# Turning x and h2 without TensorE, and the state space product in banks of its own after the second third of the feed-forward

### Which function is being tuned?

```python
h = _L0_tok_ref(log_dt, x, B, inv_A_real, A_imag, 1024)   # S4D kernel: x (64,128,64,2) -> h (64,128,1024)
h = concatenate([cls_tok, h], axis=1)                     # 129 rows of 1024 for each of 64 batches
h = h + _L0_attn_ref(_layernorm(h), ...)                  # long convolution along the last axis, and D * u
h = h + _L0_ffn_ref(_layernorm(h), ...)                   # 1024x1024 product, router with sparsemax, 8 rank-16 experts
```

### What does the change do?

- `x` comes from memory already laid out by state index, with its swapped copy, 1 KB per partition; ScalarE copies it to `p_x` (`x_to_psum`) in place of `swap` and the transposes of TensorE.
- `h2` is cut in halves by ScalarE, turned by a DMA and put together by ScalarE in `h2_t`, as `h1` is; its high and low part are then made from `h2_t`.
- The state space product writes `p_b` and stands after the second third of the feed-forward.
- `waves` moves ahead of `take_h1` on ScalarE; `u`'s low part moves to the end of the step on GpSimd; the low part of `h2` is the last work of a step on VectorE.

The diff, cut to its core:

```diff
 # SyncE
+            def turn_h2(t):
+
+                sp.wait_ge(S["h2cut"], t + 1)
+                sp.sem_inc(S["h2go"], 1)
+                sp.dma_start_transpose(h2_turned[:, :, :], h2_halves).then_inc(S["h2turn"], 16)
...
                 if more:
-                    sp.wait_ge(S["x_t"], t + 1)
-                    load_x(t + 3, 1 - par)
+                    sp.wait_ge(S["x_ps"], t + 2)
+                    load_x(t + 4, par)
+                if not (isinstance(t, int) and t == TILES):
+                    turn_h2(t + 1)
                 if not (isinstance(t, int) and t + 2 > TILES):
                     turn_h1(t + 2)
 # TensorE
-                if nxt:
-                    pe.sem_inc(S["x_go"], 1)
-                    for h in range(TH):
-                        pe.transpose(p_x[:, h * C:(h + 1) * C], x_in[:, prv, h, :], ident[0:C, 0:C])
-                        last = pe.transpose(p_x[:, (TH + h) * C:(TH + h + 1) * C], x_swap[:, prv, h, :], ident[0:C, 0:C])
-                    last.then_inc(S["x_t"], 1)
...
                 if feed:
+                    pe.wait_ge(S["h2hi"], t)
+                    pe.wait_ge(S["h2lo"], t)
                     feed_forward(t, prv, 0, n)
-                if cur:
-                    pe.wait_ge(S["h2_s"], 2 * t + 2)
-                    for k in range(NB):
-                        last = pe.transpose(p_b[:, k * P:(k + 1) * P], h2[:, k * P:(k + 1) * P], ident)
-                    last.then_inc(S["h2T"], 1)
+                if feed:
+                    feed_forward(t, prv, 1, n)
                 if nxt:
...
-                        last = three(pe, p_a[:, h * 512:(h + 1) * 512], q_hi[:, h, :], q_lo[:, h, :], *g_of, True, True)
+                        last = three(pe, p_b[:, h * 512:(h + 1) * 512], q_hi[:, h, :], q_lo[:, h, :], *g_of, True, True)
                     last.then_inc(S["h1T"], 1)
                 if feed:
-                    feed_forward(t, prv, 1, n)
                     pe.wait_ge(S["gated"], t)
 # ScalarE, a step
                 if nxt:
                     high_g(t + 1)
+                if cur:
+                    act.wait_ge(S["h2_s"], 2 * t + 2)
+                    if feed:
+                        act.wait_ge(S["h2lo"], t)
+                    act.activation(h2_halves.rearrange("p (r l) -> p r l", r=2), halves_of(h2[:, :]), ACT.Copy).then_inc(S["h2cut"], 1)
                 if n is None or n < TILES - 1:
-                    if feed:
-                        act.wait_ge(S["x_t"], t)
-                    act.wait_ge(S[f"ld_x{par}"], 16 * (turn + 2))
-                    swap(par)
-                if cur:
-                    act.wait_ge(S["h2T"], t + 1)
-                    act.activation(h2_hi[:, par, :, :].rearrange("p k c -> p (k c)"), p_b[:, :], ACT.Copy).then_inc(S["h2hi"], 1)
+                    waves(t + 2)
                 if nxt:
-                    take_h1(t + 1)
+                    take_h1(t + 1, p_b)
                 if feed:
                     act.wait_ge(S["hwT"], t)
                     if n is None or n >= 2:
                         act.wait_ge(S["o_mm"], NC * (t - 1))
                     act.activation(hw_hi[:, :], p_x[:, 0:P], ACT.Copy).then_inc(S["hw_split"], 1)
+                if nxt:
+                    part_h1(t + 1)
+                    high_u(t + 1)
+                if cur:
+                    act.wait_ge(S["h2turn"], 16 * (t + 1))
+                    act.activation(halves_of(flat_t(h2_t)), h2_turned[:, :, :].rearrange("p (r k) c -> p r (k c)", r=2), ACT.Copy)\
+                        .then_inc(S["h2_t"], 1)
+                    act.wait_ge(S["h2_t"], t + 1)
+                    act.activation(h2_hi[:, par, :, :], h2_t[:, :, :], ACT.Copy).then_inc(S["h2hi"], 1)
                 if n is None or n < TILES - 1:
-                    waves(t + 2)
                     high_q(t + 2)
-                if nxt:
-                    high_u(t + 1)
+                    act.wait_ge(S["g_prod"], t + 1)
+                    if feed:
+                        act.wait_ge(S["hw_split"], 2 * t)
+                    x_to_psum(t + 2, par, turn + 1)
 # GpSimd, a step
-                if cur:
-                    pool.wait_ge(S["u_hi_s"], t + 1)
-                    pool.tensor_tensor(u_lo, u, u_hi.bitcast(F32), ALU.subtract).then_inc(S["u_split"], 1)
...
                 if n is None or n < TILES - 1:
                     make_powers(t + 2, par)
-                    make_q(par)
+                    make_q(t + 2, par)
                 if nxt:
                     make_u(t + 1)
+                    low_u(t + 1)
 # VectorE, a step
                 if n is None or n < TILES - 1:
                     phases(t + 2)
-                if cur:
-                    dve.wait_ge(S["h2hi"], t + 1)
-                    dve.tensor_tensor(h2_lo[:, par, :, :].rearrange("p k c -> p (k c)"), p_b[:, :],
-                                      h2_hi[:, par, :, :].rearrange("p k c -> p (k c)").bitcast(F32), sub).then_inc(S["h2lo"], 1)
                 if nxt:
                     low_h1(t + 1)
...
+                if feed:
                     for c in range(NC):
                         dve.wait_ge(S["o_mm"], NC * (t - 1) + 1 + c)
                         finish(prv, c).then_inc(S["fin"], 1)
+                if cur:
+                    dve.wait_ge(S["h2hi"], t + 1)
+                    dve.tensor_tensor(h2_lo[:, par, :, :], h2_t[:, :, :], h2_hi[:, par, :, :].bitcast(F32), sub)\
+                        .then_inc(S["h2lo"], 1)
```

More of the change, by code:

```diff
@@ L109, in build @@
         powers = sb("powers", [P, 2 * PW])
-        x_in = sb("x_in", [C, 2, TH, P])
-        x_swap = sb("x_swap", [C, 2, TH, P])
+        x_in = sb("x_in", [P, 2, 2 * TH * C])
         turn_f, turn_l, turn_k = (sb(n, [P, TH, PW]) for n in ("turn_f", "turn_l", "turn_k"))
@@ L123, in build @@
         h1, h2 = sb("h1", [P, L]), sb("h2", [P, L])
+        h2_t, h2_turned = sb("h2_t", [P, NB, P]), sb("h2_turned", [P, 2 * NB, P], U16)
         h1_halves, h1_turned = sb("h1_halves", [P, 2, L], U16), sb("h1_turned", [P, 2 * NB, P], U16)
@@ L154, in build @@
                  "w_mean w_cent w_tr w_hi_s w_lo_s r_tr r_evac ar_mean ar_cent ar_done "
-                 "angles waves turn_low power_done x_sw x_t g_prod g_done g_hi_s g_split q_done q_hi_s q_split "
-                 "h1T h1_t h1hi h1lo x_go h1cut h1go h1turn h1_sb mvar1 rs1 y_mm h2_s h2T h2hi h2lo mvar2 rs2 h2b "
+                 "angles waves turn_low power_done x_ps g_prod g_done g_hi_s g_split q_done q_hi_s q_split "
+                 "h1T h1_t h1hi h1lo h1cut h1go h1turn h1_sb mvar1 rs1 y_mm h2_s h2cut h2go h2turn h2_t h2hi h2lo mvar2 rs2 h2b "
                  "ar_mm base0 gated hwT hw_split u_done u_hi_s u_split t_sum_s0 t_sum_s t_sum_hi_s t_sum_done ld_bias o_mm fin").split()
@@ L197, in build @@
         k_rows = hw[0:NB, :]
-        x_rows = a["x"].rearrange("c h n r -> c h (n r)")
+        x_tiles = a["x"].rearrange("p t k h c -> p t (k h c)")
         def heads(t):
@@ L207, in halves_of, with by_head_psum, flat_t @@
             return words.bitcast(U16).rearrange("p (l r) -> p r l", r=2)
-        by_head_psum = p_a[:, :].rearrange("p (h a c) -> p h a c", h=TH, a=NB)
+        def by_head_psum(bank):
+            return bank[:, :].rearrange("p (h a c) -> p h a c", h=TH, a=NB)
+        def flat_t(t):
+            return t[:, :, :].rearrange("p k c -> p (k c)")
+        h2_halves = flat_t(h2_t).bitcast(U16)
+        x_psum = p_x[:, 0:2 * TH * C]
         def by_head(t):
@@ L324, in _ @@
             for t in (1, 2):
-                load(x_in[:, t % 2, :, :], x_rows[:, TH * (t - 1):TH * t, :], f"ld_x{t % 2}")
+                load(x_in[:, t % 2, :], x_tiles[:, t - 1, :], f"ld_x{t % 2}")
             sp.wait_ge(S["s4_sum"], 1)
@@ L346, in load_x @@
             def load_x(t, par):
-                load(x_in[:, par, :, :], x_rows[:, bass.ds(TH * (t - 1), TH), :], f"ld_x{par}")
+                load(x_in[:, par, :], x_tiles[:, bass.ds(t - 1, 1), :].rearrange("p t f -> p (t f)"), f"ld_x{par}")
             def store(t, par):
@@ L359, in turn_h1 @@
                     .then_inc(S["h1turn"], 16)
+            def turn_h2(t):
+                sp.wait_ge(S["h2cut"], t + 1)
+                sp.sem_inc(S["h2go"], 1)
+                sp.dma_start_transpose(h2_turned[:, :, :], h2_halves).then_inc(S["h2turn"], 16)
             turn_h1(0)
-            sp.wait_ge(S["x_t"], 1)
+            sp.wait_ge(S["x_ps"], 1)
             load_x(3, 1)
+            turn_h2(0)
             turn_h1(1)
+            sp.wait_ge(S["x_ps"], 2)
+            load_x(4, 0)
+            turn_h2(1)
             turn_h1(2)
@@ L380, in _ @@
             for t in range(TILES - 3, TILES + 1):
-                turn(t, t % 2, t + 3 <= TILES)
+                turn(t, t % 2, t + 4 <= TILES)
             sp.wait_ge(S["stored0"], 16 + 32 * (TILES // 2))
@@ L492, in step @@
                 prv = 1 - par
-                if nxt:
-                    pe.wait_ge(S["x_sw"], t + 1)
-                    if feed:
```

(60 more changed lines are left out.)

### What did one profiled run look like?

How to read it: one execution, slowest core, us unless ns; L and a number is a source line. 1 busy time by engine, 2 the same in 40 slices (tenths; PEclk the granted TensorE clock), 3 DMA queues, 4 the chain that set the end, 5 groups by cost and what they waited for, 6 DMA issues and landing times.

```text
span 1595.8 us, 27216 instructions
## 1 busy us (share of the span) xinstructions
PE 1530.8 (96%) x9314; PEld 1457.1 (91%) x9314; DVE 1218.7 (76%) x2514; ACT 694.2 (44%) x825; POOL 967.4 (61%) x1209
## 2 busy tenths in 40 slices
PE   2669999999999999999999999999999999999998
PEld 1559999999999999999999999999999999999998
DVE  5767787777778777877787778777877877787774
ACT  2544444444444444434443444444444444443440
POOL 1466666666666666666666666666666666666650
PEclk9979999999999999999999999999999999999999
DMA  4312212221222221122212221222122222112211
GB/s 94 96 31 49 44 43 56 48 47 44 56 43 46 50 56 41 43 56 56 41 43 56 56 41 43 56 50 46 43 56 43 47 50 56 41 43 56 56 40 40
DMA packets 163380, 79.82 MB, mean 50 GB/s; under 512 B 148818, under 2 KB 153307, under 8 KB 163364
## 3 DMA queue, kind: packets, MB, share of 16 engines
q1 hardware_dynamic: 163364, 79.61, 22.7%
HBM read 11.69 MB, written 33.82 MB: 29 GB/s over the span
## 4 chain that ended last, share of the span: by engine, by line
PE 93%; DVE 3%; ACT 2%; DMA 1%; issue 0%; POOL 0%; SPq 0%; DVEq 0%; POOLq 0%
PE p_f L388 19%; PE p_f L389 19%; PE p_f L390 19%; PE p_a L388 9%; PE p_a L389 8%; PE p_a L390 8%; PE p_b L531 4%; PE p_a L409 2%; PE p_x L505 1%; PE p_x L389 1%; PE p_x L388 1%; PE p_x L390 1%; DMA g_b<-in_k_half 1%; PE p_x L506 0%; PE p_x L543 0%
## 5 line engine op out<-in xcount | busy, mean ns | idle before, releaser
L388 PE MATMUL p_f<-wa_hi,h_hi 128*128 128x386 f32 (+1 forms) x1560 | 535.8, 343 | 0.0
L390 PE MATMUL p_f<-wa_hi,h_lo 128*128 128x386 f32 (+1 forms) x1560 | 529.7, 340 | 0.0
L389 PE MATMUL p_f<-wa_lo,h_hi 128*128 128x386 f32 (+1 forms) x1560 | 529.4, 339 | 0.0
L388 PEld LDWEIGHTS p_f<-wa_hi,h_hi 128*128 128x128 f32 x1560 | 293.7, 188 | 4.9
L389 PEld LDWEIGHTS p_f<-wa_lo,h_hi 128*128 128x128 f32 x1560 | 295.0, 189 | 2.8
L390 PEld LDWEIGHTS p_f<-wa_hi,h_lo 128*128 128x128 f32 x1560 | 294.2, 189 | 0.0
L782 POOL TENSOR_TENSOR power<-wave,size 128x128 f32<-128x128 f32 x64 | 68.6, 1073 | 287.0 <-ACT wave L591 287.0
L842 POOL TENSOR_TENSOR h_bias<-h,biases 128x1024 f32<-128x1024 f32 x65 | 155.1, 2386 | 93.1 <-DVE h L1129 93.1
L692 ACT ACTIVATE h_hi<-p_b 128x1024 fp32r<-128x1024 f32 x65 | 66.8, 1027 | 299.6 <-PE p_b L531 299.6
L827 POOL TENSOR_TENSOR g_a<-g_a,g_b 128x1024 f32<-128x1024 f32 x64 | 153.1, 2392 | 62.5 <-DVE g_b L1063 62.5
L1085 DVE SCALAR_TENSOR_TENSOR res<-p_f,rstd,res 128x250 f32<-128x250 f32 x65 | 31.1, 478 | 192.1 <-PE p_f L390 192.1
(11 more groups left out here) (176 smaller groups left out, 3252.0 us busy)
## 6 DMA issues: line engine op xcount, KB each, us to landing
out<-res SPq DMA_DIRECT2D x129, 256.0 KB, 3.1
res<-in_L_ffn_W_base SPq DMA_DIRECT2D x8, 512.0 KB, 3.4
x_in<-in_x SPq DMA_DIRECT2D x64, 64.0 KB, 2.6
h_turned<-h_halves SPq DMA_TRANSPOSE x65, 4.3
biases<-in_L_ffn_lora_A SPq DMA_DIRECT2D x8, 64.0 KB, 3.0
h<-in_L_ffn_lora_B SPq DMA_DIRECT2D x1, 512.0 KB
h_t<-kpad SPq DMA_DIRECT2D x1, 512.0 KB, 4.8
biases<-in_L_ffn_b_base SPq DMA_DIRECT2D x1, 512.0 KB, 3.2
```

What stands on the lines that cost most here:

```text
L388: pe.matmul(o, x_hi, y_hi, start=start, stop=False)
L389: pe.matmul(o, x_hi, y_lo, start=False, stop=False)
L390: return pe.matmul(o, x_lo, y_hi, start=False, stop=stop)
```

### What were the times without the change?

| what | before |
|---|---|
| median of 3 runs | 1599.88 us (1598.55 to 1600.21) |
| the profiled execution, its time and its span | 1597.78 us, 1595.8 us |
| busy, share of the span | PE 96%, DVE 76%, POOL 61%, ACT 44% |
| chain that ended last | PE 93%, DVE 3%, ACT 2% |
| mean granted TensorE clock | 0.99 of full speed |
| busy on the transposes of x and x_swap, 800 to 900 us | 1.6 and 1.4 us, 8 instructions each, 4 tiles |
| ScalarE `h_hi<-p_b` (the high part of h2, tile of 128x1024) | 1027 ns each |
| ScalarE `h_hi<-h_t` (the same from SBUF, for h1) | 1061 ns each |
| VectorE `h_lo<-p_b,h_hi` (the low part of h2) | 1218 ns each |
| ScalarE `wave<-angle` | 303 ns each |
| ScalarE `t_hi<-q_b` (the high part of u) | 417 ns each |

### What was predicted before the run?

TensorE bounded the kernel before; after the change a ring through VectorE, ScalarE and GpSimd would, at 26.0 us a turn, some 3.1 us longer over about 62 steps, adding some 190 us: 1790 us, range 1725 to 1835 (8 in 10).

### What happened to the run time?

The kernel now needs 14.7% more time.

The changed kernel took 1834.87 us (median of 4 runs, 1833.28 to 1835.23) beside 1600.05 us for the kernel before (1598.55 to 1600.57): a ratio of 1.1467, with a 95% interval of 1.1448 to 1.1487. That is slower, as forecast, and 45 us above the predicted 1790 us: it lies only 0.1 us inside the range of 1725 to 1835 us.

What follows compares the result with a forecast made beforehand.

Steps and rivals of the forecast that it cites:

- the ring: Closed loop of waits through VectorE, ScalarE and GpSimd within one step; claimed 26.0 us a turn; slower had chance 0.89.
- products to the end of the phases: VectorE's part, from the products of the coefficients to the phases, less 0.7 us waiting for TensorE; claimed 15.2 us.
- waves with hand-overs: Waves released by VectorE's phases, with the hand-overs between engines; claimed 0.6 us.
- powers, q and u on GpSimd: GpSimd's work after the waves, from 816.16 to 821.03; claimed 4.9 us.
- u's high part, h2 put together, its high and low part: ScalarE and VectorE after u: 0.4, 2.55, 1.06 and 1.2 us, with hand-overs of 0.2.
- the 3.1 us: Claimed lengthening of a step, 26.0 us against a step of before; about 62 of 65 steps, some 190 us added.
- the idle time at the gated values: TensorE idling about 4 us a step, some of it ahead of the transpose of the gated values.
- cheap by itself: ScalarE's new copies and the second DMA transpose a step: said to fit beside the ring and cost little.
- TensorE's own pace: Step by TensorE alone without the transposes of h2 and x: some 21.3 us, 1.3 to 1.8 us less.
- Had no ring closed: Rival: a wait met a step earlier breaks or shortens the ring, TensorE keeps pace, about 1515 us; faster had chance 0.09.

### Why the prediction of a slower kernel was right

**The main cause.** The change closes a ring of in-order waits through three engines, 26.7 us long, where TensorE, which had kept the pace, needed 23.0 us a step in the mean before the change. VectorE's phases release the waves on ScalarE; the waves release the powers, q and u on GpSimd; u's high part stands on ScalarE ahead of the building of h2; h2's high part releases its low part, which ends VectorE's step ahead of the next products, and those lead to the next phases. With the work unchanged and only ScalarE's order altered (the waves moved behind the copies of h1, and u's high part to the end of the step), the kernel took 1563.3 us in place of 1834.87 us. So the order on ScalarE explains the whole loss against the kernel before and more; the other changes (TensorE's order and banks, the new copies, the second DMA transpose, the new places on GpSimd and VectorE) were all still in that kernel. With u's high part alone moved the kernel took 1717.52 us. Whether the ring could be cut as well at its links on VectorE or GpSimd was not tried.

**The sum.** I had put one turn of the ring at 26.0 us, and it measured 26.7. The terms, forecast and measured in us:

| term | forecast | measured |
|---|---|---|
| products to the end of the phases | 15.2 | 15.8 (914.27 to 930.10) |
| waves with hand-overs | 0.6 | 0.5 (930.10 to 930.62) |
| powers, q and u on GpSimd | 4.9 | 5.2 (903.91 to 909.12) |
| u's high part, h2 put together, its high and low part | 5.4 | 5.1 (909.15 to 914.27) |

The terms as I listed them come to 26.1 us, and with 22.8 us for a step of before that would have been 3.3 us more a step and not 3.1. But 22.8 us was one step, and the short kind: the steps of before take turns, and two of them run from the products at 798.85 to those at 844.78, 22.97 us each.

```profile
844.78 1.23 DVE L1063 TENSOR_TENSOR g_a<-p_x,uw 128x1024 f32<-128x1024 f32 x1 [0.21 <-issue]
```

So the 3.1 us was right for the listed terms by luck. Measured it was 26.71 less 22.97, 3.7 us a step, and 62 steps of that make 232 of the 235 us lost.

The first term, 0.6 us too short, was the one that was mis-sized, and it makes most of the 45 us (some 39 over 62 steps). I took it from the step before, less 0.7 us of waiting for TensorE. But the last part of h2 (two instructions of 128x512) does not move ahead with that wait gone: in both kernels the pair ends 1.2 us behind GpSimd's low part of the coefficients (807.26 and 808.46 before, 922.63 and 923.84 after). The pair took 2.51 us before and 3.26 us after, when it began 0.75 us earlier against the same end. The distance of 1.2 us is the same in the kernels with one and with both moves on ScalarE (917.38 behind 916.17, and 906.35 behind 905.14). That the pair is held up by GpSimd's instruction is read from these times; no run moved that instruction.

The term of GpSimd came out near by luck: of its parts, the powers took 0.47 us where I had taken 1.14 from before, and a part of q 1.61 us in place of 0.62.

**TensorE's wait and clock are effects.** The trace after shows it idle 2.7 us ahead of the product of u and at half clock for the 3.5 us that follow. I had not foreseen that wait for the coefficients; I expected the idle time at the gated values. With u's product in another bank this wait was gone, TensorE idled ahead of the gated values instead, and the kernel took 1832.26 us: the same. The half clock came with the idle time (0.53 of full speed for 2.9 us behind the new wait), so no run shows the 26.7 us ring with TensorE at full clock; that the clock costs nothing there is read from the chain of waits, in which TensorE has 2%. With u's high part alone moved the mean clock was 0.99, and the period was the 24.9 us that the shorter ring gave beforehand.

**The added work is not the main cost.** Two copies of 128x2048 halves and a DMA transpose a step came onto ScalarE and the queue; ScalarE's busy time rose from 694.2 to 951.1 us. I had called that cheap by itself, though my sum of the ring had the copy that puts h2 together in it. With all of it kept and u's high part alone moved the kernel took 1717.52 us, with the waves moved as well 1563.3 us. That copy takes 2.5 of the ring's 26.7 us, so the added work costs something where it stands in the ring; what it costs by itself was not measured.

**What the missing transposes are worth.** I put TensorE's own pace at some 21.3 us a step. With the waves and u's high part both moved, and u's product in another bank, TensorE is busy 21.6 us a step, 1.3 us less than in the kernel before (I had forecast 1.3 to 1.8), and the kernel took 1558.0 us against 1597.62 us. Had no ring closed I would have forecast 1515 us; the chain of that run (PE 47%, DVE 21%, ACT 14%, POOL 10%) and the 0.3 to 1.1 us that TensorE waits for the gated values say that a way through VectorE still ends last in part of the steps. By that run's timeline this is a longer ring over two steps, from the state space product (ended at 905.24) by h1, the waves and u to the gates of the next step (TensorE goes on with them at 928.28, 23.0 us later), and from the gates (905.59) by TensorE to the end of a state space product (927.2, 21.6 us later). The two make 44.7 us, twice the mean period of 22.33. That reading fits the times, but it is argued and was not tried.

**The waves ahead of h1.** I had counted only the waves' length in the ring and not asked what their new place does. With the waves late and u's high part left where it was the kernel took 1979.95 us, so within the ring the early waves were a gain of 145 us; with u's high part out of the way first, the late waves took it from 1717.52 to 1563.3 us. The same move has opposite signs, by whether the waves still release something that h2 waits for.

### What carries over to other kernels?

When work leaves the busiest engine for others that look idle, write down each engine's order and follow the waits once round to where you began: the longest closed ring sets the step, whatever the busy shares say (here VectorE 70%, GpSimd 57%, ScalarE 52%). In a ring, look first for an instruction whose operand comes round by another engine and that stands ahead of one that is ready: the high part of u cost 117 us that way, and moving it with the waves turned a kernel that was 15% slower into one that is 2% faster. An idle gap or a half clock on the engine that used to be the bottleneck is worth a run before it is called a cause.

### What did the hardware show that I had not expected?

VectorE and GpSimd seem to hold each other up in places of this kernel where VectorE's instruction has two inputs in SBUF. The timeline after has it both ways: GpSimd's `q_b<-power`, 0.62 us in the kernel before, takes 1.61 us when VectorE's low part of h1 begins at 905.78, just ahead of it, and 0.62 us again in the kernel whose waves alone are late, where the two lie apart; `power<-wave,size` takes 1073 ns (mean) before, beside VectorE's low part of h1, and 469 ns after, with VectorE idle; and VectorE's pair for h2 ends 1.2 us behind GpSimd's low part of the coefficients. The Trainium skill, in "SBUF — State Buffer", section "SBUF: two separate sides", calls the ports that the two engines share an exclusive lock, held for the whole instruction by whichever starts first, for a VectorE operation with two SBUF inputs as well. The traces agree with it: 3.26 us for a pair that begins at 920.58 beside a GpSimd operation that runs until 922.63, where the median of that instruction is 748 ns.
